# Joining the planes of transposed rows on GpSimd, with their loads issued one pair earlier

## The edit

The eight early and 56 late joining copies move from ScalarE's program to GpSimd's, with the same waits as before. GpSimd takes the late ones of a pair before it sends the rows of that pair; ScalarE waits only for the join's semaphore before its copy to the high part. On SyncE's queue the loads of a pair's pieces are issued after the row loads of the pair before it and ahead of that pair's store, which is one pair earlier; the first group of a block is issued in the last pair of the block before.

```diff
--- before.py
+++ after.py
@@ -86,7 +86,7 @@
         self.p_mm, self.v_x1, self.d_x1 = one("p_mm"), one("v_x1"), ring("d_x1", 3)
         self.v_bn2, self.v_mv2, self.g_ve2, self.g_r2, self.v_x2 = (
             one(n) for n in ("v_bn2", "v_mv2", "g_ve2", "g_r2", "v_x2"))
-        self.a_x2p, self.d_x2p, self.a_join = one("a_x2p"), ring("d_x2p", 2), one("a_join")
+        self.a_x2p, self.d_x2p, self.g_join = one("a_x2p"), ring("d_x2p", 2), one("g_join")
 
         self.d_s1, self.a_s1, self.v_s1 = ring("d_s1_", 2), one("a_s1"), one("v_s1")
         self.d_s2, self.a_s2, self.v_s2 = ring("d_s2_", 3), one("a_s2"), one("v_s2")
@@ -557,11 +557,11 @@
             for b in range(NB):
                 for p in range(ITEMS):
                     n = b * ITEMS + p
-                    if (b, p) in late_in and (b, p) != (0, 0):
-                        for k in late_in[b, p]:
-                            load_late(k)
                     for t in dispatched[b, p]:
                         load_xo(t)
+
+                    for k in late_in.get((b, p + 1) if p + 1 < ITEMS else (b + 1, 0), ()):
+                        load_late(k)
                     if b == NB - 1 and p == 0:
                         eng.wait_ge(s.v_plan, PLAN_ROWS)
                         for e in range(E):
@@ -675,10 +675,32 @@
                 eng.wait_ge(s.v_ul, u + 1)
                 eng.dma_start(qk_d[u], m.res[n % 3][:].bitcast(F32)).then_inc(s.d_spill[n % 3], 16)
 
+            def join_early(n):
+                if early[n] == (-1, 0):
+                    eng.wait_ge(s.p_mm, 3 * BT)
+                eng.wait_ge(s.d_s1[n % 2], nth(n, 2))
+                eng.tensor_copy(halves(m.raw1[n % 2]), planes(m.pl1[n % 2])).then_inc(s.g_join, 1)
+
+            rows_late = [n for n, (k, _) in enumerate(late) if k > 0]
+
+            def join_late(n):
+                i = rows_late.index(n)
+                if i == 0:
+                    eng.wait_ge(s.d_x1[2], nth(NT - 3, 3))
+                    eng.wait_ge(s.v_x2, NT - 2)
+                if i >= 2:
+                    eng.wait_ge(s.v_s2, rows_late[i - 2] + 1)
+                eng.wait_ge(s.d_s2[n % 3], nth(n, 3))
+                eng.tensor_copy(halves(m.raw2[late_joined(n) % 2]), planes(m.pl2[n % 3])).then_inc(s.g_join, 1)
+
             rstd_rows(0)
             for t in range(NT):
                 if t >= 1:
                     rstd_sums(t - 1)
+                if t >= 24:
+                    for n in range(3 * (t - 24), 3 * (t - 23)):
+                        if early[n][0] < 0:
+                            join_early(n)
                 if t + 1 < NT:
                     rstd_rows(t + 1)
             rstd_sums(NT - 1)
@@ -726,6 +748,9 @@
 
             for b in range(NB):
                 for p in range(ITEMS):
+                    for n in late_in.get((b, p), ()):
+                        if late[n][0] > 0:
+                            join_late(n)
                     for t in dispatched[b, p]:
                         send_rows(t)
 
@@ -839,24 +864,6 @@
                         m.x2p[:, :, part], m.x2[:].bitcast(U16).rearrange("p (h n two) -> p two h n", two=2, h=2)[:, part])
                 ins.then_inc(s.a_x2p, 1)
 
-            def join_early(n):
-                if early[n] == (-1, 0):
-                    eng.wait_ge(s.p_mm, 3 * BT)
-                eng.wait_ge(s.d_s1[n % 2], nth(n, 2))
-                eng.copy(halves(m.raw1[n % 2]), planes(m.pl1[n % 2])).then_inc(s.a_join, 1)
-
-            rows_late = [n for n, (k, _) in enumerate(late) if k > 0]
-
-            def join_late(n):
-                i = rows_late.index(n)
-                if i == 0:
-                    eng.wait_ge(s.d_x1[2], nth(NT - 3, 3))
-                    eng.wait_ge(s.v_x2, NT - 2)
-                if i >= 2:
-                    eng.wait_ge(s.v_s2, rows_late[i - 2] + 1)
-                eng.wait_ge(s.d_s2[n % 3], nth(n, 3))
-                eng.copy(halves(m.raw2[late_joined(n) % 2]), planes(m.pl2[n % 3])).then_inc(s.a_join, 1)
-
             def early_high(n):
                 if n == 0:
                     eng.wait_ge(s.p_mm, 3 * BT)
@@ -864,8 +871,7 @@
                     eng.wait_ge(s.p_en, NT)
                     eng.wait_ge(s.p_att, NT)
                 if early[n][0] < 0:
-                    join_early(n)
-                    eng.wait_ge(s.a_join, early_joined(n))
+                    eng.wait_ge(s.g_join, early_joined(n))
                 else:
                     eng.wait_ge(s.d_s1[n % 2], nth(n, 2))
                 eng.copy(early_piece(n)[1], early_raw(n)).then_inc(s.a_s1, 1)
@@ -927,8 +933,7 @@
                 if late[n][0] > 1 and late[n][1] == 0:
                     eng.wait_ge(s.p_up, ITEMS * (late[n][0] - 1))
                 if late[n][0] > 0:
-                    join_late(n)
-                    eng.wait_ge(s.a_join, late_joined(n))
+                    eng.wait_ge(s.g_join, late_joined(n))
                 else:
                     eng.wait_ge(s.d_s2[n % 3], nth(n, 3))
                 eng.copy(late_piece(n)[1], late_raw(n)).then_inc(s.a_s2, 1)
```

## What the kernel has to compute

```python
# x: (4, 1024, 1024) f32, ctx: (4, 1024, 512) f32
q = ctx @ Wq.T + bq;  k = ctx @ Wk.T + bk                 # 128 wide
x = x + softmax(q @ k.T)-mix of layernorm(x)              # attention over 1024 rows, 4 batches
xn = layernorm(x)                                         # 4096 rows of 1024
scores = sigmoid(xn @ gate_w.T)                           # 8 experts, the best 2 are taken
shared = silu(xn @ sw1.T) * (xn @ sw3.T) @ sw2.T          # hidden width 704
routed = grouped swiglu in bf16 of (xn * score), sent back to its row
out = x + shared + routed
```

## The kernel as it stood

| | |
|---|---|
| median of 3 runs | 1834.81 us (1829.33 to 1835.94) |
| the profiled execution | 1826.08 us, span 1824.4 us, granted TensorE clock 0.992 |
| TensorE busy | 1770.7 us (97%) |
| VectorE busy | 751.8 us (41%) |
| ScalarE busy | 650.0 us (36%) |
| GpSimd busy | 214.2 us (12%) |
| chain that ended last | PE 80%, ACT 6%, DMA 6%, DVE 3%, issue 2%, SyncE's queue 2% |
| of it `pl<-x2p_d` (the transposing loads) | 6% |
| of it `raw<-pl` (the joining copy, L858) | 3% |
| `raw<-pl` on ScalarE in all | 56 copies, 75.5 us, 1349 ns each |

### One profiled run, no edit

The page is one execution under the profiler, slowest core; times in us unless marked ns, Lnnn a source line. Parts: engine busy times, 40 slices in busy tenths (PEclk is TensorE's granted clock), DMA queues, the critical chain, the costliest instruction groups (busy, mean ns, idle before and its releaser), DMA issues.

```text
span 1824.4 us, 24646 instructions
## 1 busy us (share of the span) xinstructions
PE 1770.7 (97%) x8141; PEld 1261.7 (69%) x8141; DVE 751.8 (41%) x1290; ACT 650.0 (36%) x838; POOL 214.2 (12%) x343
## 2 busy tenths in 40 slices
PE   8899999999999899999999999999999999999999
PEld 6678888887778678768778744444444444688887
DVE  5666666666633222222224022222422222275665
ACT  5655545457555354354353012112311122111110
POOL 0111111111101110110111100000000000222221
PEclk9999999999999999999999999999999999999999
DMA  6446544458646354354354799995699997577775
GB/s 243 159 166 212 193 172 168 169 175 235 209 106 163 92 149 104 98 145 98 98 146 160 177 165 196 187 180 114 121 198 185 181 180 133 180 263 259 257 260 181
DMA packets 289715, 313.73 MB, mean 172 GB/s; under 512 B 209984, under 2 KB 219328, under 8 KB 288704
## 3 DMA queue, kind: packets, MB, share of 16 engines
q1 hardware_dynamic: 259632, 219.08, 44.8%
q0 software_dynamic: 19744, 74.46, 18.4%
q10 hardware_dynamic: 10224, 18.62, 3.6%
HBM read 190.91 MB, written 107.48 MB: 164 GB/s over the span
## 4 chain that ended last, share of the span: by engine, by line
PE 80%; ACT 6%; DMA 6%; DVE 3%; issue 2%; SPq 2%; ACTq 0%; DVEq 0%
PE ps_c L1656 12%; PE ps_b L1668 10%; PE ps_a L1515 9%; PE ps_b L1515 8%; PE ps_b L1585 8%; PE ps_a L1656 7%; DMA pl<-x2p_d 6%; PE ps_a L1585 6%; PE ps_a L1699 3%; PE ps_d L1699 3%; PE ps_b L1699 3%; PE ps_c L1699 3%; ACT raw L858 3%; PE ps_c L1492 2%; PE ps_d L1498 1%
## 5 line engine op out<-in xcount | busy, mean ns | idle before, releaser
L1656 PE MATMUL ps_c<-we,rt_gt 128*128 x1136 | 307.8, 353 | 3.7 <-DVE rt_rh L1394 3.7
L1585 PE MATMUL ps_a<-xt,wu 128*128 128x512 f32 x1152 | 266.1, 390 | 0.0
L1585 PEld LDWEIGHTS ps_a<-xt,wu 128*128 128x128 f32 x1152 | 215.6, 188 | 44.7
L1585 PE MATMUL ps_b<-xt,wu 128*128 128x512 f32 x960 | 222.5, 390 | 0.0
L1656 PE MATMUL ps_a<-we,rt_gt 128*128 x568 | 215.3, 379 | 0.0
L1585 PEld LDWEIGHTS ps_b<-xt,wu 128*128 128x128 f32 x960 | 179.6, 188 | 37.8
L1668 PE MATMUL ps_b<-we,rt_ht 128*128 x852 | 197.2, 381 | 5.3 <-issue 3.4
L1656 PEld LDWEIGHTS ps_c<-we,rt_gt 128*128 128x128 bf16 x1136 | 111.1, 98 | 112.0 <-issue 5.4
L991 ACT ACTIVATE rl_sil<-ps_c 128x192 f32<-128x192 f32 (+1 forms) x142 | 58.1, 461 | 285.7 <-PE ps_a L1656 285.7
L1668 PEld LDWEIGHTS ps_b<-we,rt_ht 128*128 128x128 bf16 x852 | 83.7, 98 | 103.7 <-issue 8.4
L1394 DVE TENSOR_TENSOR rt_rh<-rl_sil,ps_c 128x192 bf16<-128x192 f32 x71 | 25.1, 354 | 291.9 <-ACT rl_sil L991 291.9
(11 more groups left out here) (224 smaller groups left out, 2416.5 us busy)
## 6 DMA issues: line engine op xcount, KB each, us to landing
we<-in_w POOLq DMA_DIRECT2D x32, 704.0 KB, 7.2
y_d<-rl_y ACTq DMA_DIRECT2D x71, 256.0 KB, 3.9
rows_xraw<-in_xt SPq DMA_DIRECT2D x32, 512.0 KB, 4.6
rows_xr<-in_x SPq DMA_DIRECT2D x32, 512.0 KB, 3.5
x_d<-rows_xr SPq DMA_DIRECT2D x32, 512.0 KB, 2.9
x2p_d<-rows_x2p SPq DMA_DIRECT2D x32, 512.0 KB, 2.6
hid_xo<-x_d SPq DMA_DIRECT2D x32, 512.0 KB, 4.7
late_xd<-x_d SPq DMA_DIRECT2D x32, 512.0 KB, 5.1
```

The source lines that it names most:

```text
L1585: ins = eng.matmul(bank[:, i], m.wu[k][:, hw, c, :], xb[:, hx, c, :], start=first and c == 0, stop=last and c == DC - 1)
L1656: ins = eng.matmul(to, m.gt[t % GR][:, c, :], m.we[:, bass.ds(place + (c * 2 * HID + first), cols)], start=c == 0, stop=c == DC - 1)
```

## On the chip

New time over old: 0.9869, so faster.

The changed kernel took 1805.51 us (median of 4, 1804.54 to 1817.72) against 1832.07 us before (median of 4), a ratio of 0.9869 with a 95% interval of 0.9821 to 0.9918. Measured again on another chip, both versions gave 1805.08 and 1831.22 us, 0.984 (0.9806 to 0.9874). The change gains 26.6 us in the first comparison and 26.1 us in the second.

The account below looks back on a forecast made before the run. The prediction took TensorE to bound the kernel, busy 1770.7 of 1824.4 us. From 1834.8 us it took off 19, the 22.2 us gate wait less 3 left, giving 1816 us, between 1808 and 1832.

Parts of the forecast that it names:

- What bounds the stage: Hidden-layer stage: TensorE bounds the kernel; its only named wait there is the next block's gate product, 22.2 us in all.
- The sum: Whole kernel: 22.2 us of gate wait less 3 left in place, so 1834.8 - 19 = 1816 us.
- early joins: Attention stage: joins on GpSimd stand ahead of the next tile's reciprocal root, which has slack; no cost counted.
- gate wait removed: Next block's gate product: loads issued a pair earlier remove its 22.2 us of TensorE wait, except 3 us.
- The wait that is left: Next block's gate product: the margin is thin, so 3 of the 22.2 us of wait stay.
- just in time: Third pair: GpSimd joins after sending rows; the last piece ends near 668.1, the pair at about 668.4.
- The strongest way to a slower kernel: GpSimd's joins: strided 16-bit copy takes 3 us, gates wait about 7 us each, 28 us more, 1863 us; chance of slower 0.09.

## Looking back

### Why the prediction was right in direction and too small in size

**The main cause** is the earlier issue of the transposing loads, and it alone. With only the loads moved, the kernel took 1791.65 us against 1831.22 before; with only the joins moved to GpSimd it took 1832.67; with both, 1805.08. The loads alone are worth 39.6 us. Moving the joins on top of them gives 13.4 us of that back; in the profiles, 10.4 us of this are a longer hidden-layer stage (519.5 to 529.9) and 1.6 us a later start of the first gate product (492.0 to 493.6).

**What bounds the stage** was read rightly: TensorE is the bound, and its only loss in the hidden-layer stage was the wait for the last piece of the next block's rows. Before, SyncE issued the last two loads only after the second pair's product and store, ScalarE could not join before 9.4 us into the third pair, and the gate product stood 3 us late. Issued a pair earlier, the loads are off that path: with the loads alone moved, TensorE's wait of 22.2 us was gone.

**The sum was mis-sized.** It said 19 us: the 22.2 us of wait, less 3 us. It took the wait for the whole price of a stall, and put at nothing what TensorE does after one. The runs show a second part: after an idle stretch TensorE often resumes on the lower level of its clock, 1.2 instead of 2.4 GHz (granted clock 0.50 after 5.06 us of idle time), and the gate product runs through it. That happened at once after three of the seven waits in the first profile of the kernel before, and after five in a second one. The two groups of gate products were busy for 56.5 us in that first profile, 66.6 us in the second, 52.2 us after the change, and 50.2 us where nothing waited:

```profile
L1598 PE MATMUL ps_c<-xt,keep_g 128*16 128x512 f32 x64 | 28.4, 444 | 22.2 <-DVE xt L1190 22.2
L1599 PE MATMUL ps_c<-xt,keep_g 128*16 128x512 f32 x64 | 28.1, 440 | 0.0
...
L1603 PE MATMUL ps_c<-xt,keep_g 128*16 128x512 f32 x64 | 26.2, 409 | 7.7 <-DVE xt L1195 7.7
L1604 PE MATMUL ps_c<-xt,keep_g 128*16 128x512 f32 x64 | 26.0, 406 | 0.0
```

(The first two lines are of the kernel before, the last two of the changed one.) So the kernel before lost 22.2 + 6.3 = 28.5 us in its first profile, and its hidden-layer stage was 548.1 against 519.5 us with the loads alone, 28.6 us longer. In the second profile it was 24.7 + 16.4 = 41.1 us by the same sum and 39.7 us by the stages. (Matmuls overlap in these groups, so the sums are near and not exact.)

The predicted 1816 us and the measured 1805.5 lie 10.5 us apart. Of these, 2.7 us are the base: the forecast was counted down from 1834.8 us, and with one more run the median of the kernel before was 1832.07. The rest is a gain of 26.6 us where 19 was forecast: the half clock added more than the longer wait that was left, and the early joins, took away. The measured time is 2.5 us below the range of 1808 to 1832, about as much as the base moved.

Both versions were profiled twice. The terms, in us gained, from the first pair of profiles and from the second:

| term | predicted | first pair | second pair |
|---|---|---|---|
| gate wait removed | 19.2 | 14.5 (22.2 to 7.7) | 17.0 (24.7 to 7.7) |
| half clock after the waits | not in the sum | 4.3 (56.5 to 52.2) | 14.4 (66.6 to 52.2) |
| hidden-layer stage as measured, where the two terms act | 19.2 | 18.3 (548.1 to 529.8) | 29.3 (559.2 to 529.9) |
| early joins: later start of the first gate product | 0, "has slack" | -2.6 (492.1 to 494.7) | -1.8 (491.8 to 493.6) |
| routed stage | 0 | 5.0 (532.8 to 527.8) | -0.7 (527.3 to 528.0) |
| span | 19 | 20.7 | 26.8 |

The stages add up to the spans. The medians, 26.6 us apart, lie with the second pair: the profile that the prediction was read from showed the kernel before with little of the half clock.

The 5.0 us of the routed stage are not the change's. Over eight profiles of six kernels that stage took 527.3 to 528.0 us in five, the second profile of the kernel before among them, and 532.8, 533.8 and 535.2 us in three. In each of these three TensorE stood still once, for 3.4, 4.6 and 4.9 us, for no reason that the profile names ("issue"), each time at another place; in the five others no such stop was longer than 0.5 us. The three lines, of the first profile of the kernel before, of the loads alone and of the joins ahead of the sending:

```profile
PE ps_b L1668 <- issue: 3.4, 1, 3.4
...
PE ps_b L1668 <- issue: 4.6, 1, 4.6
...
PE ps_b L1675 <- issue: 5.0, 2, 4.9
```

**The wait that is left** was predicted at 3 us and measured at 7.7. The order of events was as forecast: GpSimd sends the rows first and joins behind them, which was to be "just in time". ScalarE's SiLU was forecast 0.2 us after the end of the second pair and the last piece 10.5 us after SiLU; the trace has 1.2 us and 10.9. Two sizes were off. A join took GpSimd 1.36 us, not 1.1 to 1.2. And VectorE's subtraction grew beside GpSimd's copies; it was 693 ns each before. From the page of the changed kernel (busy us, mean ns):

```profile
L1195 DVE TENSOR_TENSOR xt<-raw,xt 128x512 fp32r<-128x512 f32 x56 | 57.3, 1026 | 100.1 <-ACT xt L939 99.5
...
L694 POOL COPY raw<-pl 128x1024 uint16<-128x1024 uint16 x56 | 74.3, 1357 | 78.5 <-DMA pl<-x2p_d 66.1
```

Where the subtraction's growth counts is the second group, ahead of SiLU. The third join of that group needs the buffer that the first subtraction reads, and stood 0.56 us for it:

```profile
653.56 1.08 DVE L1195 TENSOR_TENSOR xt<-raw,xt 128x512 fp32r<-128x512 f32 x1 [6.79 <-ACT xt L939]
...
654.70 1.35 POOL L694 COPY raw<-pl 128x1024 uint16<-128x1024 uint16 x1 [0.56 <-DVE xt L1195]
...
656.08 0.62 ACT L939 CAST xt<-raw 128x512 fp32r<-128x512 f32 x1 [1.29 <-POOL raw L694]
656.61 0.59 ACT L947 ACTIVATE hid_sh<-ps_b 128x512 f32<-128x512 f32 x1
```

With the joins taken ahead of the sending the gate wait vanished, although the subtractions still averaged 809 ns; so the order is the cause of the remaining wait, and these sizes only set its length.

**The strongest way to a slower kernel** that the prediction named, a strided 16-bit copy of 3 us on GpSimd, did not happen: GpSimd's 1.36 us is the same as ScalarE's 1.35.

**The early joins** were put at nothing, because they stand ahead of the next tile's reciprocal root, which has slack. The root did have it: in the changed kernel GpSimd stood idle behind the joins for 2.90 us, until VectorE had that tile's statistics. The joins cost time all the same: the first gate product started at 491.0 to 492.1 us in the four profiles with them on ScalarE and at 493.6 to 494.7 us in the four with them on GpSimd. TensorE's wait for the rows' low part grew from 2.0 to 3.3 us, and with the early joins back on ScalarE it was 1.7 us. The joins follow another reciprocal root, that of the tile before, and the chain to the wait runs through both (changed kernel):

```profile
443.38 0.55 POOL L671 TENSOR_TENSOR keep_rstd<-keep_ve,keep_half_neg 128x1 f32<-128x1 f32 x1
443.88 2.60 POOL L682 COPY raw<-pl 128x1024 uint16<-128x1024 uint16 x2
...
454.88 0.19 POOL L663 TENSOR_TENSOR keep_ve<-keep_mv,keep_eps 128x1 f32<-128x1 f32 x1 [2.90 <-DVE keep_mv L1087]
```

Which part of the 2 us is this order and which is VectorE's slower subtractions was not taken apart.

**What stays open.** With the loads alone the kernel is 7 us faster by the medians than with the joins on GpSimd ahead of the sending, with the same hidden-layer stage; the start of the first gate product explains 2.1 us of it (492.0 against 494.1), and the rest was not taken apart. Why TensorE stands still once in the routed stage of some executions is not known either.

### What to carry to other kernels

Where a chain of load, copy and split ends a wait, ask first when its load is issued: an engine that idles for its data looks overloaded in the chain of waits. Moving the copy to an idle engine helps only if that engine reaches it in time; here its own queued work stood in front, and a copy with no wait ahead of it stayed best where it was. A wait of TensorE is priced with what follows it: look at the granted clock and at the mean of the next matmuls, and take two profiles where the price may differ between executions.

### What the runs showed of the hardware that was not expected

GpSimd copied 128x1024 16-bit elements, interleaving two planes, in 1357 ns, as fast as ScalarE's 1349 ns.

VectorE's subtraction of two operands in SBUF grew from 693 to a mean of 1026 ns, at most 1773 ns, in the changed kernel, which has such copies on GpSimd, while its product with one operand in PSUM kept its 677 to 689 ns, beside a copy too (the 0.69 us in the timeline of the joins ahead of the sending). The Trainium skill, in "GPSIMD Engine Reference", Specifications, says that GpSimd's SBUF interfaces are shared with VectorE, with contention against instructions with two SBUF inputs. The trace agrees in which of the two slowed down. Some copies were longer too, up to 2.37 us among the early ones.

The price of TensorE's idle time did not follow its length. In the second profile of the kernel before, 2.06 us of idle time were followed at once by matmuls of 0.61 us, on the lower level of the clock, while after 4.08 us the first four took 0.40 us and only the fifth 0.61 us. In the first profile 3.11 us were followed by 0.61 us and 2.98 us by 0.41 us. In the changed kernel 2.29 us were followed by 0.61 us; with the early joins back on ScalarE the same wait, 2.21 us, was followed by 0.41 us. None of the 15 waits of 1.08 to 1.10 us in these two kernels' three profiles was followed by a slow matmul.
